# The last attention with its exponentials made once per node and carried in the gathered rows, and its experts regrouped

### What does this kernel compute?

```python
def _L3_gnn_ref(x, edge_index, W, att_src, att_dst, bias):
    h = jnp.einsum('nf,fhd->nhd', x, W)                 # 8 heads of 32
    a_src = jnp.sum(h * att_src, axis=-1)
    a_dst = jnp.sum(h * att_dst, axis=-1)
    src, dst = edge_index
    e = jax.nn.leaky_relu(a_src[src] + a_dst[dst], 0.2)
    e_max = jax.ops.segment_max(e, dst, num_segments=N)
    e_exp = jnp.exp(e - e_max[dst])
    denom = jax.ops.segment_sum(e_exp, dst, num_segments=N)
    alpha = e_exp / (denom[dst] + 1e-16)
    out = jax.ops.segment_sum(h[src] * alpha[:, :, None], dst, num_segments=N)
    return jax.nn.relu(out.reshape(N, -1) + bias)

def _moe(tokens, router_w, w1, b1, w2, b2):             # L3_ffn, 8 experts, top 2
    probs = jax.nn.softmax(tokens @ router_w.T, axis=-1)
    rw, re = jax.lax.top_k(probs, 2)
    rw = rw / jnp.maximum(rw.sum(-1, keepdims=True), 1e-12)
    combine = jnp.zeros((N, E)).at[jnp.arange(N)[:, None], re].set(rw)
    out = tokens
    for e in range(8):
        h = jax.nn.gelu(tokens @ w1[e] + b1[e], approximate=False)
        out = out + combine[:, e:e + 1] * (h @ w2[e] + b2[e])
    return out

x = x + _L3_gnn_ref(_layernorm(x), edge_index, L3_gnn_W, L3_gnn_att_src, L3_gnn_att_dst, L3_gnn_bias)
x = x + _L3_ffn_ref(_layernorm(x), ...)
```

### What does the change do?

The stage before (`prepare`, called for `l3p`) takes a bound on the source scores from the norm of the weights and writes rows of 296 values instead of 264: 8 heads of 33 (32 values of `h` and a one), two exponentials for each head (of the score less the bound, and of 0.2 times that) and the 8 scores themselves. In `l3a` the weight of an edge is the larger of two products of such an exponential with a factor of the receiving node; the factors of all tiles are made by one activation at the start. The running maximum, the exponential for each buffer and the rescaling of older sums are gone; all buffers of a tile are added in one PSUM group. Scores that lie further than 60 below the bound are taken in further passes, so everything stands in a loop over `bands`, whose count is computed on the chip from the bound (twice the bound over 60, and one). The numerators are also added to an accumulator for each tile. The experts work in groups of 4, 4, 4, 4, 4, 3 and 2 tiles, and in the last five tiles their steps are placed earlier.

```diff
--- before.py
+++ after.py
...
+    if powers is not None:
+        DH, VW = width // H, width + H
+        PW = VW + 2 * H
+        row_width = PW + H
...
+                def edges():
+                    dve.wait_ge(edged, 1)
+                    ch.add(dve.tensor_scalar(edge[:, 0:1], edge[:, 3:4], -1.0, None, ALU.mult))
+                    ch.add(dve.tensor_scalar(edge[:, 1:2], edge[:, 3:4], -SLOPE, None, ALU.mult))
+                    ch.add(dve.tensor_scalar(edge[:, 2:3], edge[:, 3:4], -powers.SPAN, None, ALU.add))
+                    ch(dve.tensor_scalar(bands_f[:, :], edge[:, 3:4], 2.0 / powers.SPAN, 1.0, ALU.mult, ALU.add))
+                    dve.sem_inc(edges_in, 1)
+                    ch(dve.tensor_copy(powers.bands_i[:, :], bands_f[:, :]))
+                    ch(dve.tensor_copy(powers.left[:, :], powers.bands_i[:, :]))
+                def cuts(i):
+                    dve.wait_ge(raised, i + 1)
+                    for at in (VW, VW + H):
+                        ch.add(dve.scalar_tensor_tensor(turn_rows(i, at, at + H), turn_rows(i, PW, PW + H), edge[:, 2:3], turn_rows(i, at, at + H),
+                                                        ALU.is_gt, ALU.mult))
+                    ch.join()
+                    dve.sem_inc(cut, 1)
...
+                        if powers is not None:
+                            ch.add(dve.tensor_copy(out_rows[:, t, PW:PW + H], ps[:, 3 + j, width:width + H]))
...
+                    if powers is not None and i:
+                        cuts(i - 1)
...
+                def raises(i):
+                    if i == 0:
+                        act.wait_ge(edges_in, 1)
+                    act.wait_ge(taken, (i + 1) * U)
+                    act.activation(turn_rows(i, VW, VW + H), turn_rows(i, PW, PW + H), ACT.Exp, bias=edge[:, 0:1])
+                    act.activation(turn_rows(i, VW + H, PW), turn_rows(i, PW, PW + H), ACT.Exp, bias=edge[:, 1:2], scale=SLOPE).then_inc(raised, 1)
...
+                    if powers is not None:
+                        pool.wait_ge(cut, t // U + 1)
...
-    RW = D + H
+    PW = VW + 2 * H
+    RW = PW + H
+    SPAN, KEPT = powers.SPAN, 1.0 - SLOPE
...
     G, ADDED = 4, SLOTS // 2
-    SIZES = (1,) + (G,) * ((c.NT - 1) // G)
+    SIZES = (G,) * 5 + (3, 2)
...
-            attend(0, [], [])
+            last = len(SIZES) - 1
+            for t in range(G):
+                attend(t, [], [])
             for j in range(G):
-                attend(1 + j, pair(2 * j, 0, 1, 0), pair(2 * j + 1, 0, 1, 0))
-            for j in range(G):
-                attend(1 + G + j, pair(2 * j, 1, G, 1), pair(2 * j + 1, 1, G, 1))
-            last = len(SIZES) - 1
-            with eng.Fori(3, last + 1) as i:
+                attend(G + j, pair(2 * j, 0, G, 0), pair(2 * j + 1, 0, G, 0))
+            with eng.Fori(1, G) as i:
                 for j in range(G):
-                    attend((i - 1) * G + (j + 1), pair(2 * j, i - 1, G, G), pair(2 * j + 1, i - 1, G, G))
-            for k in range(4):
-                steps([(8 + k, last - 1, G), (k, last, G)])
-            steps([(k, last, G) for k in range(4, 12)])
-        first_of = lambda g, size: 0 if size == 1 else (g - 1) * G + 1
+                    attend((i + 1) * G + j, pair(2 * j, i, G, G), pair(2 * j + 1, i, G, G))
+            fifth = lambda *places: [x for place in places for x in pair(place, 4, G, G)]
+            sixth = lambda *places: [x for place in places for x in pair(place, 5, 3, G)]
+            attend(20, fifth(0), fifth(1, 2))
+            attend(21, fifth(3, 4), fifth(5))
+            attend(22, fifth(6), fifth(7))
+            attend(23, sixth(0, 1), sixth(2, 3))
+            attend(24, sixth(4, 5), sixth(6, 7) + [(8, 5, 3), (9, 5, 3)])
+            if between is not None:
+                between()
+            steps([(0, last, 2), (1, last, 2), (10, 5, 3), (2, last, 2), (11, 5, 3)])
+            steps([(k, last, 2) for k in range(3, 12)])
+        first_of = lambda g, size: FIRST[g] if isinstance(g, int) else g * G
 
         buffer = lambda o: got[:, bass.ds((o % RING_MAIN) * (SLOTS * RW), SLOTS * RW)].rearrange("p (s w) -> p s w", w=RW)
...
+        totals = lambda t: ps[:, bass.ds(5 + t % 2, 1), 0:VW].rearrange("p o n -> p (o n)")
...
+                bands = bands_of(pool)
+                with pool.Fori(0, bands) as b:
+                    with pool.Fori(0, rounds) as q:
+                        for a in range(RING_MAIN):
+                            when(pool, c, idx_in[a], (q + 1) * 16)
+                            when(pool, c, freed, q * RING_MAIN + (a + 1))
...
-                def older_totals(t, o):
-                    act.wait_ge(aged, 1)
-                    act.sem_clear(aged)
-                    when(act, c, summed, o + t + 2)
-                    for k in range(H):
-                        ins = act.activation(weighed_rows(o)[:, SLOTS, k, :], totals(o - 1)[:, k * (DH + 1):(k + 1) * (DH + 1)],
-                                             ACT.Copy, scale=older_of(o)[:, k:k + 1])
-                    ins.then_inc(scaled, 1)
...
-                def sums(t, o, opening):
+                bands = bands_of(pe)
+                def sums(t, o, opening, closing):
                     when(pe, c, valued, o + t + 1)
-                    rows_now = weighed_rows(o)
+                    rows_now = weighed_rows(o + t)
                     for k in range(ADDED):
-                        ins = pe.matmul(totals(o), c.ident[:, :], rows_now[:, k, :, :].rearrange("p h d -> p (h d)"),
-                                        start=(k == 0), stop=opening and k == ADDED - 1)
-                    if not opening:
-                        when(pe, c, scaled, o)
-                        ins = pe.matmul(totals(o), c.ident[:, :], rows_now[:, SLOTS, :, :].rearrange("p h d -> p (h d)"),
-                                        start=False, stop=True)
+                        ins = pe.matmul(totals(t), c.ident[:, :], rows_now[:, k, :, :].rearrange("p h d -> p (h d)"),
+                                        start=opening and k == 0, stop=closing and k == ADDED - 1, skip_group_check=True)
                     ins.then_inc(summed, 1)
 
                 def tile(t, begins, ends, at):
-                    sums(t, begins // SLOTS, True)
+                    first, last = begins // SLOTS, ends // SLOTS
+                    when(pe, c, drained, t + 1)
+                    sums(t, first, True, False)
                     at(0)
-                    with pe.Fori(begins // SLOTS + 1, ends // SLOTS + 1) as o:
-                        sums(t, o, False)
+                    with pe.Fori(first + 1, last) as o:
+                        sums(t, o, False, False)
+                    sums(t, last, False, True)
...
+                def band_factors():
+                    ch(dve.tensor_scalar(dist[:, :, :], er, upper[:, :], None, ALU.add))
+                    ch.add(dve.scalar_tensor_tensor(m[:, :, :], dist[:, :, :], SLOPE, dist[:, :, :], ALU.mult, ALU.max))
+                    ch.add(dve.tensor_scalar(factors[:, :, 0:H], dist[:, :, :], KEPT, 0.0, ALU.mult, ALU.min))
+                    ch.add(dve.tensor_scalar(factors[:, :, H:2 * H], dist[:, :, :], -KEPT, 0.0, ALU.mult, ALU.min))
+                    ch.join()
+                    ch(dve.tensor_tensor(factors[:, :, 2 * H:3 * H], m[:, :, :], ref[:, :, :], ALU.subtract))
+                    ch(dve.tensor_scalar(factors[:, :, 2 * H:3 * H], factors[:, :, 2 * H:3 * H], 0.0, None, ALU.min))
+                    dve.sem_inc(apart, 1)
...
+                def next_powers():
+                    ch.restart()
+                    ch(dve.tensor_scalar(flags[:, :, :], den[:, :, :], 0.0, 0.5, ALU.is_gt, ALU.subtract))
...
+                def weights_of(t, o, row):
 
                     when(dve, c, arrived, o + 1)
-                    er = c.er[:, bass.ds(t * 8, H)].unsqueeze(1).broadcast_to([P, SLOTS, H])
-                    ch(dve.tensor_tensor(e[:, 0:SLOTS, :], buffer(o)[:, :, D:RW], er, ALU.add))
+                    mine = factors[:, bass.ds(t, 1), 0:2 * H].broadcast_to([P, SLOTS, 2 * H])
+                    ch(dve.tensor_tensor(q[:, :, :], buffer(o)[:, :, VW:PW], mine, ALU.mult))
+                    ch(dve.tensor_tensor(p[:, :, :], q[:, :, 0:H], q[:, :, H:2 * H], ALU.max))
                     if row is not None:
-                        ch(dve.tensor_tensor(e[:, 0:SLOTS, :], e[:, 0:SLOTS, :], mask_of(masks, row, H), ALU.add))
-                    ch(dve.scalar_tensor_tensor(e[:, 0:SLOTS, :], e[:, 0:SLOTS, :], SLOPE, e[:, 0:SLOTS, :], ALU.mult, ALU.max))
-                    ch(dve.tensor_reduce(top[:, :], e[:, :, :].rearrange("p s h -> p h s"), AX, ALU.max))
-                    if not opening:
-                        dve.wait_ge(exped, 1)
-                        dve.sem_clear(exped)
-                    ch(dve.tensor_tensor(d[:, :, :], e[:, :, :], top[:, :].unsqueeze(1).broadcast_to([P, SLOTS + 1, H]), ALU.subtract))
-                    dve.sem_inc(shifted, 1)
```

(152 more changed lines are left out.)

188 lines of the change are left out of this document (121 added, 67 removed).

### What does the profiler show before the change?

The page is one execution under the profiler, slowest core; times in us unless marked ns, Lnnn a source line. Parts: engine busy times, 40 slices in busy tenths (PEclk is TensorE's granted clock), DMA queues, the critical chain, the costliest instruction groups (busy, mean ns, idle before and its releaser), DMA issues. The chain is left out here.

```text
span 5004.7 us, 72580 instructions
## 1 busy us (share of the span) xinstructions
PE 3154.4 (63%) x16499; PEld 2329.9 (47%) x16500; DVE 3072.0 (61%) x7378; ACT 1801.8 (36%) x3688; POOL 1953.4 (39%) x1879
## 2 busy tenths in 40 slices
PE   0531065698798695377844799768244566666667
PEld 0431055586686584355632344456223344444445
DVE  8887687687688656244537754542456666666663
ACT  0143043476575121144421544322123443433332
POOL 1136400200200251677732000036377776766651
PEclk9999999899898697588977899889667788888889
DMA  1412244552552323211225454422443333333340
GB/s 33 78 20 45 19 169 197 182 158 83 192 157 82 115 65 107 93 37 37 42 58 201 148 174 159 155 82 66 142 99 98 98 95 84 92 85 86 80 73 22
DMA packets 316390, 501.29 MB, mean 100 GB/s; under 512 B 142854, under 2 KB 230989, under 8 KB 314152
## 3 DMA queue, kind: packets, MB, share of 16 engines
q1 hardware_dynamic: 188710, 259.82, 16.5%
q0 software_dynamic: 83376, 189.53, 14.8%
q10 hardware_dynamic: 44114, 50.05, 2.9%
HBM read 366.97 MB, written 137.50 MB: 101 GB/s over the span
## 5 line engine op out<-in xcount | busy, mean ns | idle before, releaser
L2399 POOL DMA_INDIRECT l3a_got<-rows,l3a_idx x832 | 909.3, 1093 | 372.1 <-issue 251.6
L2488 PE MATMUL ps<-l3a_v,ident 128*128 x1016 | 381.4, 539 | 514.6 <-DVEq L2631 513.0
L1660 PE MATMUL ps<-l0a_all_rows,l0a_w 128*128 128x257 f32 x2500 | 558.4, 384 | 40.8 <-DVE l0a_w L1769 39.7
L2488 PEld LDWEIGHTS ps<-l3a_v,ident 128*128 128x128 f32 x1016 | 257.6, 265 | 620.6 <-issue 565.4
L1660 PEld LDWEIGHTS ps<-l0a_all_rows,l0a_w 128*128 128x128 f32 x2500 | 472.9, 191 | 127.0 <-issue 57.4
L2070 PE MATMUL ps<-l2a_table,l2a_count 128*128 128x512 bf16 x1875 | 409.3, 381 | 38.2 <-ACT l2a_count L1995 38.2
L2861 POOL DMA_INDIRECT l1a_got<-rows,l1a_idx x336 | 335.6, 999 | 117.4 <-issue 117.4
L2434 ACT ACTIVATE l3a_v<-ps,l3a_older x816 | 186.1, 290 | 408.3 <-PE ps L2493 347.2
L2070 PEld LDWEIGHTS ps<-l2a_table,l2a_count 128*128 128x128 bf16 x1875 | 184.0, 98 | 263.8 <-issue 46.1
L2624 DVE TENSOR_TENSOR l3a_v<-l3a_got,ps 128x2048 f32 x127 | 290.5, 2287 | 1.1 <-issue 1.1
L2884 PE MATMUL ps<-xt,l1w_w 128*128 x640 | 194.6, 460 | 119.4 <-ACT l1a_h L2939 74.4
(11 more groups left out here) (1017 smaller groups left out, 6643.3 us busy)
## 6 DMA issues: line engine op xcount, KB each, us to landing
l0a_held<-counts SPq DMA_DIRECT2D x130, 640.0 KB
counts<-count_held SPq DMA_DIRECT2D x13, 3200.0 KB
l2a_held<-counts SPq DMA_DIRECT2D x65, 640.0 KB, 3.8
l3a_got<-rows,l3a_idx POOLq DMA_INDIRECT x832
l_y<-l1a_y_sb ACTq DMA_DIRECT2D x20, 640.0 KB, 3.2
l2a_table<-rows SPq DMA_DIRECT2D x16, 640.0 KB, 5.2
l2a_state<-l1a_fresh ACTq DMA_DIRECT2D x1, 9984.0 KB
l2a_seen<-l2a_state POOLq DMA_DIRECT2D x12, 768.0 KB, 6.0
```

Source lines behind the costliest of these rows:

```text
L1660: ins = pe.matmul(sums_of(n, k, D + 1), w[:, at, k * P:(k + 1) * P], all_rows[:, at, 1:RW], start=(at == 0), stop=(at == HI - 1))
L2399: pool.indirect_dma_start(out=got[:, at:at + RW], out_offset=None, in_=rows[:, :], in_offset=bass.IndirectOffsetOnAxis(ap=idx[:, a, k:k + ...
L2488: ins = pe.matmul(totals(o), c.ident[:, :], rows_now[:, k, :, :].rearrange("p h d -> p (h d)"), start=(k == 0), stop=opening and k == ADDE ...
```

### How fast was the old version?

| | us |
|---|---|
| time, median of 3 runs (lowest to highest) | 5011.81 (5007.93 to 5014.72) |
| span of the profiled execution, first to last instruction | 5004.7 |
| stage `l3a`, from its first instruction at 3595.7 to the end | 1309.0 |
| first to last gather of `l3a` (3600.85 to 4872.65) | 1271.8 |
| after the last gather | 132.05 |

### What happened to the run time?

The edit cost 1.4% of the run time.

The change makes the kernel slower: 5080.89 us (5077.51 to 5086.12, 4 runs) against 5010.43 us (5007.93 to 5014.72, 4 runs), ratio 1.0137 with a 95% interval of 1.0124 to 1.015: small, but clear of the noise. The profiled execution took 5086.12 us, its span is 5084.4 us. One pass over the scores sufficed: 832 gathers, as before.

A forecast was written before the change was run, and what follows sets the result against it. The prediction took GpSimd's gathers to pace the last stage. Buffer waits (-105), the stretch behind the last gather (-43) and added work (+8) sum to -140 us, so 5011.8 becomes 4872 us, between 4830 and 4925.

The forecast's parts named there:

- The pace of a gather would stay: Last stage, first to last gather: GpSimd's 832 gathers keep their pace although rows grow, so no change from them.
- 105 of the 120.4 us of waiting for a buffer would go: Between first and last gather: VectorE does less, so GpSimd's waits for free buffers shrink by 105 us; 15 stay.
- 43 us less behind the last gather: After the last gather: smaller expert steps and less lag of VectorE take 43 us off the 132.
- 8 us more ahead of the gathers: Stage before and start of the last: extra copies, exponentials, cuts, a memset and the factors add 8 us.
- The way to the other side: Last stage: VectorE keeps buffers as long, opening costs 20 us, tail gives nothing: about 5032 us; chance of slower 0.04.

The follow-up runs named there:

- both edits: The kernel after with the edge weights back in PSUM and the experts grouped and placed as before: 4939.22 us, ratio 0.9879 to before.

### Why was the prediction wrong?

The prediction forecast 4872 us, 140 us less than before; the kernel took 5080.89 us, 70 us more than before (5010.43). The main cause is that each gather became slower: the change put a second operand of VectorE's largest instruction into SBUF, and gathers issued during it had to wait.

**The pace of a gather would stay. This is the step that failed.** GpSimd's gathers pace the stage, and the prediction kept their 1093 ns since their number stays and the DMA engines were busy for only 0.37 of the time. It looked at the transfers of the gather and not at what VectorE does beside it. For each buffer VectorE multiplies the gathered rows by the edge weights and then folds them in an addition. The change moved the weights from PSUM to SBUF, so that both operands of the multiplication come from SBUF. A gather issued within such an instruction ends only 0.87 to 0.88 us after it. In the kernel before this happened almost only with the folding addition (a fold from 4205.82 to 4207.08, a gather from 4206.02 to 4207.95), after with the multiplication of 2.36 us too: gathers held by it account for 191 of the 225 us that gathers take above 1.00 us each, where the kernel before has 77 us in all. The mean gather went from 1093 to 1270 ns, 147.3 us over 832 gathers, and that is what made the kernel slower. Three runs show it: with the weights alone put back into PSUM the changed kernel had a mean gather of 1090 ns and took 4958.88 us, ratio 0.9901 to before; the kernel before with its weights alone moved to SBUF had 1284 ns and took 5083.11 us, ratio 1.015; and the kernel before with rows padded to the new width of 288 words kept 1088 ns and 5001.9 us, so the bytes are not it. The Trainium skill states this in "SBUF — State Buffer", section "Who interferes with whom": a VectorE instruction with two inputs in SBUF contends with a GpSimd instruction that reads SBUF, and the one issued second waits for the whole of the other. The traces agree where the gather comes second: 2.48 us instead of 1.00 for a gather, which reads its indices in SBUF, when it is issued within the multiplication. They differ from it in the other order, where by the same rule the multiplication would wait: a multiplication that started 0.59 us into a gather of 1.04 us took 2.36 us, and all 127 lie between 2357 and 2412 ns (mean 2360, forecast about 2360).

**105 of the 120.4 us of waiting for a buffer would go.** 88.8 went, though part of that because a slow GpSimd needs its buffers later: with the weights in PSUM the waits were 67.3 us, 53.6 of them in about the last five tiles, so at the old pace of the gathers the change takes away 53. The prediction had allowed 15 us for denser steps of the experts.

**43 us less behind the last gather.** 13.4 came. The experts' products were sized well: the forecast had 58 us of TensorE instead of 84, a difference of 26, and TensorE's busy time there fell by 22 us (102.19 to 80.06). The term also counted on less waiting for VectorE, and that went the other way: the time in which TensorE is not busy there rose from 29.9 to 38.6 us. In it stands one wait of 8.81 us for VectorE, which begins the closing of the last tile only 27.7 us after the last fold. TensorE's granted clock behind the last gather was also lower, 0.80 against 0.93. From 4984.4 to 4995.0 us it was 0.50 (1.2 GHz), after waits of 2.35, 2.19 and 3.27 us between the sums of the last buffers, and a step's first product that began in it took 5.49 us; at 1.00 (2.4 GHz) the same product took 2.74 us.

The term further left out that the same steps, moved ahead, stand between the gathered buffers of the last tiles, where VectorE executes in order and waits for TensorE (8.00 us at one place) with the next buffer ready. With the experts' old groups and places put back alone, the stretch behind the last fold was 20.8 us longer, but the last buffer was done 46.7 us sooner after the first gather, and the kernel took 5056.17 us, ratio 1.0095 against 1.0137: the regrouping costs some 21 us. With the weights in PSUM it costs perhaps 11, within the intervals.

**8 us more ahead of the gathers.** It was 16.5, in two pieces. The first write of a node's row comes 30.5 us after the start of the statistics instead of 18.0, since it now comes behind the bound, the exponentials and the cuts of its five tiles; and from the last of these writes to the first gather it is 15.0 us instead of 9.5. In that time VectorE clears the accumulator, one instruction of 5.39 us, and signals the free buffers only behind it; the profile puts GpSimd's wait down to VectorE's signal, and the first gather starts 1.0 us behind the clearing. No run moved it, so how much of the 5.5 us it costs stays open.

**These terms alone would have missed too.** With the weights back in PSUM, and so with the gathers at their old pace, the kernel was 48 us faster than before and not 140. The waits for a free buffer gave 52 us less than was forecast and the stretch behind the last gather 30 us less, and the way to the first gather cost 8 us more. That kernel's 4958.88 us lie outside the 4830 to 4925 us of the forecast.

**The way to the other side** that the prediction named was VectorE keeping the buffers as long as before, with 5032 us. The waits for buffers fell instead; the direction came from the gathers themselves, which was not among the ways named.

Open is a part of the 80 us between the spans: stages that the change does not touch, ahead of `l3p`, end 7.8 us later. The changed kernels with the old groups or with the weights in PSUM also reached that point 5 to 7 us later (3545.5 and 3546.1 us) than the kernels before with weights in SBUF or wide rows (3540.5 and 3539.0) on the same chip. In the kernel with both edits, on another chip, that point came at 3533.8 us, so it need not be an effect of the change at all. No run explains it. The further passes over far scores were never taken here.

### What carries over to other kernels?

Where GpSimd's gathers pace a stage, ask of each VectorE instruction beside them how many of its tensor operands lie in SBUF; with one of the two in PSUM the multiplication left the gathers alone (1090 against 1270 ns), at the same length of its own. Moving a small operand from PSUM to SBUF is no neutral tidying. And work that is moved from the end into a loop is not free because its engine has time: if an engine that executes in order must wait in it for another, everything behind it in its queue waits as well.

### What did the runs show of the hardware?

- A gather of 128 rows took GpSimd 1.00 us alone, and up to 3.16 us when it fell into VectorE's instructions with both operands in SBUF. It ended 0.87 to 0.88 us after the instruction that held it: multiplication to 4307.89, gather to 4308.77, and fold to 4309.50, gather to 4310.37, in the kernel before with its weights in SBUF.
- With one operand in PSUM (multiplications of 2.29 and 2.35 us) the gathers within took 1.00 us.
- The multiplication with both operands in SBUF was not held up by a gather already under way: 2.36 us when it started 0.59 us into one.
- Rows of 1152 instead of 1056 bytes did not change a gather: 1088 against 1093 ns.
